# Per-tile normalisation ahead of layer 1, a later start of GpSimd's third-group split, and moved fill matmuls in a two-block transformer kernel

**Trace summary.** How to read it: one execution, slowest core, us unless ns; L and a number is a source line. 1 busy time by engine, 2 the same in 40 slices (tenths; PEclk the granted TensorE clock), 3 DMA queues, 4 the chain that set the end, 5 groups by cost and what they waited for, 6 DMA issues and landing times.

```text
span 151.2 us, 4035 instructions; the slowest of 8 cores (147.4 to 151.2 us)
## 1 busy us (share of the span) xinstructions
PE 130.4 (86%) x1167; PEld 73.8 (49%) x1167; DVE 95.1 (63%) x259; ACT 77.2 (51%) x147; POOL 63.4 (42%) x191
## 2 busy tenths in 40 slices
PE   5989989668988988897896999999878889779993
PEld 2245554323433333533443579665344556339882
DVE  0494768879798999896723434656888742333511
ACT  4412445468888888677870140533459974412400
POOL 7382779884662322235003783843377210022000
PEclk9999999999999999999999978999999999999999
DMA  4997211001111111101681000270000000000000
GB/s 110 161 248 257 67 52 40 17 20 26 22 28 26 24 26 28 22 17 26 192 232 36 31 27 5 36 276 7 0 2 0 4 0 4 2 0 4 0 0 20
DMA packets 7428, 7.93 MB, mean 52 GB/s; under 512 B 5364, under 2 KB 6154, under 8 KB 7118
## 3 DMA queue, kind: packets, MB, share of 16 engines
q1 hardware_dynamic: 7408, 7.68, 18.9%
HBM read 6.55 MB, written 0.07 MB: 44 GB/s over the span
## 4 chain that ended last, share of the span: by engine, by line
PE 57%; DVE 14%; issue 12%; POOL 8%; ACT 3%; DMA 3%; DVEq 1%; POOLq 0%; SPq 0%; ACTq 0%
PE ps L1067 7%; DVE nmx L751 5%; PE ps L1045 4%; PE ps L1135 4%; PE ps L1366 4%; PE ps L895 4%; PE ps L1023 3%; PE ps L1331 3%; DMA X<-in_x 3%; PE ps L1276 3%; PE ps L920 2%; ACT arena L541 2%; PE ps L1263 2%; PE ps L1334 2%; PE ps L1117 2%
## 5 line engine op out<-in xcount | busy, mean ns | idle before, releaser
L751 DVE TENSOR_REDUCE nmx<-ps 128x2 f32<-128x1024 f32 x32 | 38.3, 1219 | 4.4 <-PE ps L1023 4.1
L541 ACT ACTIVATE arena<-ps 128x512 f32<-128x512 f32 x64 | 34.7, 595 | 10.2 <-PE ps L1045 8.4
L895 PE MATMUL ps<-warm 128*128 128x512 bf16 x69 | 21.8, 424 | 2.4 <-DVE warm L683 1.6
L1067 PE MATMUL ps<-arena,vS 128*32 128x256 f32 x256 | 16.9, 384 | 1.1 <-DVE o_tok L719 0.6
L1045 PE MATMUL ps<-qmT,kqT 64*128 64x256 bf16 x128 | 12.6, 271 | 3.1 <-ACT arena L541 3.1
L369 POOL CAST qk<-nmx 128x2 bf16<-128x2 f32 x32 | 6.2, 193 | 20.1 <-DVE nmx L751 19.4
L1023 PE MATMUL ps<-kqT 64*128 64x512 bf16 x64 | 12.6, 385 | 0.7 <-DVE kqT L709 0.5
L318 POOL TENSOR_TENSOR rstd<-ve,minus_half 128x2 f32<-128x2 f32 (+1 forms) x7 | 4.9, 698 | 19.1 <-DVE ve L631 19.1
L895 PEld LDWEIGHTS ps<-warm 128*128 128x128 bf16 x69 | 6.8, 108 | 11.0 <-issue 8.6
L1067 PEld LDWEIGHTS ps<-arena,vS 128*32 128x32 f32 x256 | 7.2, 109 | 7.0 <-issue 4.4
L832 DVE TENSOR_REDUCE nmx<-ps 128x2 f32<-128x1024 f32 x8 | 9.6, 1216 | 0.5 <-PE ps L1249 0.5
(11 more groups left out here) (175 smaller groups left out, 241.7 us busy)
## 6 DMA issues: line engine op xcount, KB each, us to landing
w<-in_w_e SPq DMA_DIRECT2D x1, 1296.0 KB, 8.7
w_m<-in_w SPq DMA_DIRECT2D x1, 1152.0 KB, 5.8
w_m<-in_ada_cols SPq DMA_DIRECT2D x1, 870.0 KB, 10.3
qmT<-qk SPq DMA_TRANSPOSE x32, 2.3
wq_m<-in_wqkv SPq DMA_DIRECT2D x2, 216.0 KB, 8.6
w_tail<-in_w_tails SPq DMA_DIRECT2D x2, 153.3 KB
arena<-in_ada_cols SPq DMA_DIRECT2D x1, 290.0 KB, 6.3
X<-in_x SPq DMA_DIRECT2D x1, 288.0 KB, 4.1
```

The lines of the kernel that those rows point to most:

```text
L541: act.activation(prob0[:, g % NPROB, 2 * (n % 2) + hh, 2 * cp:2 * cp + 2, :].rearrange("p c q -> p (c q)"), ps[:, EX_BANK + v % NEX, :], A ...
L751: v.tensor_reduce(nmx[:, k, :], ps[:, b:b + 2, :], AX.X, ALU.max, negate=True).then_inc(a0["m_max"], 1)
L895: mm(ps[:, bank, :], warm[:, 0:P], warm[:, :], start=True, stop=True)
L1067: last = mm(ps[RG * h:RG * (h + 1), PV_BANK[g], 0:SU], vS[:, hg, c, h, :], prob0[:, g % NPROB, h, c, :], start=(c == 0), stop=(c == T - 1) ...
```

**Starting point.**

| what | value |
|---|---|
| measured, median of 3 | 151.61 us |
| profiled execution, its time | 152.75 us |
| its span on the slowest core (core 6) | 151.2 us |
| PE busy | 130.4 us (86%) |
| DVE busy | 95.1 us (63%) |
| ACT busy | 77.2 us (51%) |
| POOL busy | 63.4 us (42%) |
| fill matmuls (L895) | 69, 21.8 us |
| layer 1's row maxima (L832) | 8 of 1.216 us |
| chain that ended last | PE 57%, DVE 14%, issue 12%, POOL 8% |

**Task.**

```python
# layer 0
mod = silu(c) @ ada_w + ada_b                      # shifts, scales, gates
h = modulate(layer_norm(x, ln1_w, ln1_b), sh_msa, sc_msa)
x = x + g_msa * attention(h, wq, wk, wv, wo, wo_b)
h = modulate(layer_norm(x, ln2_w, ln2_b), sh_mlp, sc_mlp)
x = x + g_mlp * (gelu(h @ fc1_w + fc1_b) @ fc2_w + fc2_b)
# layer 1
q, k, v = modulate(ln(x), sh_msa, sc_msa) @ w_qkv + b_qkv
x = x + g_msa * (softmax(q @ k.T / 3) @ v @ w_proj + b_proj)
xn = modulate(ln(x), sh_mlp, sc_mlp)
cw = top2_softmax(xn @ w_gate)                     # 4 experts
x = x + g_mlp * sum_e cw[e] * (gelu(xn @ w1[e] + b1[e]) @ w2[e] + b2[e])
```

**Change tried.** It splits the second unit of norm 2 into two units of one tile, stores hT and hR by token column, and moves the variance of tile 2 ahead of tile 3's residual. VectorE splits head group 1 in one go for all tiles, after group 0's last keys; GpSimd starts group 2 when VectorE has split both of its groups. TensorE transposes the maxima ahead of the exponentials' scores of the pair before, and fill matmuls are added, moved and taken out.

```diff
@@ -47,8 +47,10 @@
 
 
 CB_BANK, GATE_BANK = 5, (3, 7)
-Z_BANK = ((6, 7), (3, 3), (1, 3), (1,))
-ZT_BANK = ((0, 1), (2, 6), (0, 2), (2,))
+Z_BANK = ((6, 7), (3, 3), (1, 3, 2), (1,))
+ZT_BANK = ((0, 1), (2, 6), (0, 7, 1), (2,))
+
+NORM_UNITS = ((range(0, 2), range(2, 4)), (range(0, 2), range(2, 4)), (range(0, 2), range(2, 3), range(3, 4)), (range(1),))
 QKV_BANK = ((2, 0, 6, 1), (6, 5, 4, 0))
 V0_BANK = (4, 5)
 KQ0_BANK = (7, 6, 4, 5, 7, 6, 7, 7)
@@ -120,8 +122,8 @@
 
         X = sb("X", [P, T, D])
         z = sb("z", [P, T, 2 * P])
-        hT = sb("hT", [P, U, SU])
-        hR = sb("hR", [P, U, SU])
+        hT = sb("hT", [P, S])
+        hR = sb("hR", [P, S])
         qk32 = sb("qk32", [P, 2, NHG, T, GW])
         qk = sb("qk", [P, 2, NHG, T, G4, PW], bf16)
 
@@ -263,7 +265,10 @@
             eng.tensor_tensor(kd[:, :, 4], kr, kd[:, :, 2], ALU.subtract).then_inc(sem_, 1)
 
         def norm_tiles(n, u):
-            return range(u * TU, (u + 1) * TU) if n < 3 else range(1)
+            return NORM_UNITS[n][u]
+
+        def columns_of(n, u):
+            return slice(NORM_UNITS[n][u].start * P, NORM_UNITS[n][u].stop * P)
 
         @block.sync
         def _(sp):
@@ -442,9 +447,12 @@
                 gate_products(i)
             rstd_of(2, 1)
             tails_normalised(2, 1)
+            pool.wait_ge(ln[2]["zr"], TU + 1)
+            rstd_of(2, 2)
+            tails_normalised(2, 2)
             pool.wait_ge(s["qk_ev"], 2 * T)
 
-            pool.wait_ge(a1["spv"], 1 + NSPLIT * NHV[1] + NSPLIT_K)
+            pool.wait_ge(a1["spv"], 1 + NSPLIT_K + NSPLIT * NHV[1])
             split_group(pool, a1["spp"], 0, 2, range(1), range(T), sp_p)
             pool.wait_ge(a1["spp"], NSPLIT)
             g3 = (pool, a1["spp"], NSPLIT, 3, range(1), range(T), sp_p)
...
@@ -567,6 +575,7 @@
             for t in range(TU):
                 qk_out(1, t)
             modulate(2, 1)
+            modulate(2, 2)
             for t in range(TU, T):
                 qk_out(1, t)
             for t in range(T):
...
@@ -796,12 +805,15 @@
             residual_ffn(2)
             tile_sums(2, 2)
             tile_variance(2, 2)
+            variance_eps(2, 1)
             residual_ffn(3)
             tile_sums(2, 3)
             tile_variance(2, 3)
-            variance_eps(2, 1)
+            variance_eps(2, 2)
             normalise(2, 1)
+            normalise(2, 2)
             tails(2, 1)
+            tails(2, 2)
 
             def outputs1(g0, n):
                 v.wait_ge(a1["ot"], (1, 0, 2, 3)[g0])
@@ -814,11 +826,10 @@
 
             v.wait_ge(s["qk_ev"], T + TU)
             v.memset(qk[:, 0, :, 0, :, MXC:MXC + 2], 0.0).then_inc(a1["spv"], 1)
-            for hg in range(NHV[1]):
-                split_group(v, a1["spv"], 1 + NSPLIT * hg, hg, range(1), range(TU), sp_v[:, hg])
+            split_group(v, a1["spv"], 1, 0, range(1), range(TU), sp_v[:, 0])
             v.wait_ge(s["qk_ev"], 2 * T)
-            for hg in range(NHV[1]):
-                split_keys(v, a1["spv"], 1 + NSPLIT * NHV[1] + NSPLIT_K * hg, hg, range(TU, T), sp_v[:, hg])
+            split_keys(v, a1["spv"], 1 + NSPLIT, 0, range(TU, T), sp_v[:, 0])
+            split_group(v, a1["spv"], 1 + NSPLIT + NSPLIT_K, 1, range(1), range(T), sp_v[:, 1])
 
             def queries_less_max(n):
                 v.wait_ge(a1["qm_tr"], n + 1)
@@ -898,13 +909,13 @@
                 if n == 0:
                     pe.wait_ge(s["consts_in"], 16)
                 for k, t in enumerate(norm_tiles(n, u)):
-                    pe.wait_ge(ln[n]["z"], TU * u + k + 1)
+                    pe.wait_ge(ln[n]["z"], t + 1)
                     last = pe.transpose(ps[:, Z_BANK[n][u], k * P:(k + 1) * P], z[:, t, 0:P], idf[:, :])
                 last.then_inc(ln[n]["zt"], 1)
 
             def transpose_tails(n, u):
                 for k, t in enumerate(norm_tiles(n, u)):
-                    pe.wait_ge(ln[n]["zr"], TU * u + k + 1)
+                    pe.wait_ge(ln[n]["zr"], t + 1)
                     last = pe.transpose(ps[:, ZT_BANK[n][u], k * P:(k + 1) * P], z[:, t, P:2 * P], idf[:, :])
                 last.then_inc(ln[n]["ztr"], 1)
 
...
@@ -1185,16 +1196,20 @@
             up_main(0, range(1))
             outputs_to_tokens0(7)
             project_first_heads0(1)
+            keep_warm(4, 1)
             transpose_last_heads0(1)
             up_main(0, range(1, 2))
+            keep_warm(4, 1)
             project_last_heads0(1)
             up_main(0, range(2, NM0 - 1))
             pe.wait_ge(s["wf_in"], 48)
             up_tails(0, UP_ORDER)
             up_main(0, range(NM0 - 1, NM0))
             up_tails(0, (NM0 - 1,))
+            keep_warm(4, 1)
             transpose_main(1, 1)
             transpose_tails(1, 1)
+            keep_warm(4, 1)
             pe.wait_ge(s["gated"], GATED0)
             pe.wait_ge(s["ones_h"], 1)
             down(0)
@@ -1211,20 +1226,24 @@
             pe.wait_ge(s["wt1_in"], 16 * TU)
             project_main(1, 0)
             project_tails(1, 0)
-            keep_warm(7, 4)
+
+            keep_warm(1, 1)
             transpose_main(2, 1)
             transpose_tails(2, 1)
-            keep_warm(7, 3)
-            project_main(1, 1)
-            project_tails(1, 1)
-            keep_warm(1, 8)
+            keep_warm(0, 1)
+            transpose_main(2, 2)
+            transpose_tails(2, 2)
+            for u in (1, 2):
+                project_main(1, u)
+                project_tails(1, u)
+            keep_warm(7, 8)
 
             def transposes_kq1(n):
                 hg, pp, _ = pair_of(n)
                 if hg >= NHV[1]:
                     pe.wait_ge(a1["spp"], NSPLIT * (hg - NHV[1] + 1))
                 else:
-                    pe.wait_ge(a1["spv"], 1 + NSPLIT * NHV[1] + NSPLIT_K * (hg + 1))
+                    pe.wait_ge(a1["spv"], 1 + NSPLIT_K + NSPLIT * (hg + 1))
                 if n >= 4:
                     pe.wait_ge(a1["kq_ev"], 1 if n == 4 else n)
                 for kq, tn in ((1, T), (0, 1)):
@@ -1299,9 +1318,9 @@
             for n in range(NPAIR):
                 if n + 2 < NPAIR:
                     max_scores1(n + 2)
+                transposes_qm1(n)
                 if n:
                     exp_scores1(n - 1)
-                transposes_qm1(n)
                 if n + 4 < NPAIR:
                     transposes_kq1(n + 4)
                 if n in PV1_STEP:
@@ -1312,7 +1331,7 @@
             keep_warm(2, 2)
             group_outputs1(3)
             outputs_to_tokens1(2, 1)
-            keep_warm(2, 1)
+            keep_warm(2, 2)
             pe.wait_ge(a1["on"], 4)
             pe.transpose(ps[0:GD, OT_BANK[1][0], 0:P], o_tok[:, 0, 0:GD], idf[:, :]).then_inc(s["heads_tr"], 1)
             outputs_to_tokens1(3, 1)
...
```

More of the change, by code:

```diff
@@ L482, in modulate @@
                 act.wait_ge(ln[n]["zt"], u + 1)
-                act.activation(hT[:, u, 0:w], ps[:, Z_BANK[n][u], 0:w], ACT.Identity,
+                act.activation(hT[:, columns_of(n, u)], ps[:, Z_BANK[n][u], 0:w], ACT.Identity,
                                scale=ab_a[:, n, 0:1], bias=ab_b[:, n, 0:1]).then_inc(ln[n]["h"], 1)
@@ L654, in tails @@
                 v.wait_ge(ln[n]["ztr"], u + 1)
-                v.tensor_scalar(hR[:, u, 0:w], ps[:, ZT_BANK[n][u], 0:w], ab_a[:, n, 1:2], ab_b[:, n, 1:2],
+                v.tensor_scalar(hR[:, columns_of(n, u)], ps[:, ZT_BANK[n][u], 0:w], ab_a[:, n, 1:2], ab_b[:, n, 1:2],
                                 ALU.mult, ALU.add).then_inc(ln[n]["r"], 1)
@@ L661, in modulate_main @@
                 v.wait_ge(ln[n]["zt"], u + 1)
-                v.tensor_scalar(hT[:, u, 0:w], ps[:, Z_BANK[n][u], 0:w], ab_a[:, n, 0:1], ab_b[:, n, 0:1],
+                v.tensor_scalar(hT[:, columns_of(n, u)], ps[:, Z_BANK[n][u], 0:w], ab_a[:, n, 0:1], ab_b[:, n, 0:1],
                                 ALU.mult, ALU.add).then_inc(ln[n]["h"], 1)
@@ L919, in project_main @@
                     k0 = 0 if l == 0 or t == 0 else D
-                    mm(ps[:, QKV_BANK[l][t], k0:c1], hT[:, u, (t % TU) * P:(t % TU + 1) * P], wq_m[:, l, k0:c1],
+                    mm(ps[:, QKV_BANK[l][t], k0:c1], hT[:, t * P:(t + 1) * P], wq_m[:, l, k0:c1],
                        start=True, stop=False)
@@ L929, in project_tails @@
                     g = RG * (t % TU)
-                    mm(ps[:, QKV_BANK[l][t], k0:c1], hR[g:g + KT_, u, (t % TU) * P:(t % TU + 1) * P],
+                    mm(ps[:, QKV_BANK[l][t], k0:c1], hR[g:g + KT_, t * P:(t + 1) * P],
                        w_tail[g:g + KT_, W_QKV[l] + k0:W_QKV[l] + c1], start=False, stop=True, tile_position=(g, 0)).then_inc(s["qkv_mm"], 1)
@@ L934, in project_values @@
                 for t in range(T):
-                    mm(ps[:, V0_BANK[t % TU], (t // TU) * D:(t // TU + 1) * D], hT[:, t // TU, (t % TU) * P:(t % TU + 1) * P], wq_m[:, 0, 2 * D:3 * D],
+                    mm(ps[:, V0_BANK[t % TU], (t // TU) * D:(t // TU + 1) * D], hT[:, t * P:(t + 1) * P], wq_m[:, 0, 2 * D:3 * D],
```

(16 more changed lines are left out.)

**Effect.** Run time went up by 2.0%.

The changed kernel takes 154.53 us (median of 4 runs, 154.43 to 155.8), beside 151.73 us for the kernel before (4 runs): a ratio of 1.0198, 95% interval 1.0151 to 1.0244. The forecast was 150.4 us.

A forecast was written before the change was run, and what follows sets the result against it. Two stretches decide: TensorE's clock dip near 88 us and the chain behind the FFN through keys, GpSimd's splits and scores. Terms -1.5 x 0.55, +0.3, +0.2, -0.6 gave about -0.9 us; likeliest, dip gone, 150.4 us, range 149.0 to 152.1.

The forecast's parts named there:

- GpSimd's late start gives back the 1 us won: 0 to +0.4 us: Layer 1's head-group splits: GpSimd waits for both VectorE groups, cancelling the keys' 1 us gain; 0 to +0.4 us at 116 us.
- a sooner first maximum: VectorE's first row maximum in layer 1 could start near 109.1 us instead of 110.29 us.
- a later GpSimd: GpSimd's third-group split was put at 108.9 us, 0.5 us after 108.40 us, and takes 2.8 us.
- The way it named for a slower kernel, 152.1 us: Dip stays on the slowest core; fills and GpSimd's late start, 0.4 us each and more, outweigh the new order.
- The fills lift the low clock near 88 us, worth 1.5 us, 55% likely: Fill matmuls in idle time ahead of the down-projection lift TensorE's clock dip on the slowest core: 1.5 us, 55%.
- The fills' own cost, put at 0.3 us: Two of four fills stand before and between transposes on the chain: up to 0.4 us, +0.3 us in the sum.
- Together 150.4 us: Whole kernel: the likeliest case, with the dip near 88 us gone; the weighted sum was about -0.9 us.
- its terms (-1.5, +0.3, +0.2 and -0.6 us): Whole-kernel sum: -1.5 (x 0.55) clock, +0.3 fills, +0.2 GpSimd's later start, -0.6 order of transposes and scores.
- The last keys land 1.0 us sooner, as tile 3 no longer holds tile 2 back: Behind the FFN: keys' last copy, at 106.74 us, lands 1.0 us sooner; five fills go, one tile's normalisation left last.
- The new order of transposes and scores saves 0.6 us: Layer 1 attention: transposing maxima ahead of the exponentials' scores removes VectorE waits and about 0.5 us of chain; -0.6 us.
- VectorE's short waits: Waits like that of 0.45 us ahead of a copy, which the new order of transposes and scores would take away.

**Why the prediction was wrong.**

**The main cause.** GpSimd now begins the third head group's split only when VectorE has split both of its own groups, and GpSimd's parts of the first row maximum queue behind that split. TensorE, which needs them for the first transposed maximum, stands idle for 1.58 us instead of 0.28 us, on every core, and within the wait or up to 2.6 us behind it its granted clock falls from 1.00 to 0.50 (of the two levels 2.4 and 1.2 GHz, the lower) for 3.4 to 10.2 us. With only GpSimd's start moved back ahead of VectorE's second group, that wait fell to 0.4 us at most, all eight cores kept the clock in that stretch, and the kernel took 151.75 us beside 151.72 us for the kernel before. With GpSimd as late as in the change and seven fill matmuls in the gap the clock stayed up too, and the ratio to the kernel before was 1.0053 in place of 1.0198. So of the 2%, about 0.5% is the late start itself and about 1.4% the clock, each known to about half a per cent. The kernel before with the late start alone waited 1.16 us and came to 1.0064, with a low clock on five of eight cores.

The Trainium skill, page "TensorE: Matmul & The Clock Gate", section "A second HAM failure mode: psum-queue depth-cycling", tells of a kernel in which TensorE idles briefly between groups of matmuls, often enough to swing between the two levels. The trace agrees that short idle times can be enough: on the slowest core the longest wait was 1.58 us, but over the 4 us from 108 us TensorE was busy for only 1.77 us. It shows one fall on each core in this stretch, not a swinging back and forth.

**"GpSimd's late start gives back the 1 us won: 0 to +0.4 us."** This step failed twice. The delay was seen, but its size was wrong: with the clock at full, the stretch from the first of layer 1's projections to the output projection took 32.7 us with the late start and 31.85 us with GpSimd early, 0.85 us more. GpSimd was expected to start its split 0.5 us later than before. It started 1.24 us later, counted from the first of layer 1's projections (9.75 against 8.51 us), since the keys, whose last copy VectorE's splits wait for, did not land 1.0 us sooner as forecast but 0.2 us. And the prediction never asked what TensorE does while it waits. It forecast both ends of the new gap (a sooner first maximum, a later GpSimd) and priced the clock at 88 us, but did not ask for the clock behind this gap. The way it named for a slower kernel, 152.1 us, also held the old low clock at 88 us and no new one.

**"The fills lift the low clock near 88 us, worth 1.5 us, 55% likely."** The mechanism was right: in the profile of the changed kernel no core was low there, and with the four fills taken out of it two cores were. Over all profiles, 7 of 24 cores are low near 88 us in the three kernels without the fills, and none of the 37 read in the five with them. The gain was mis-sized: with these fills alone in the kernel before, the ratio was 0.9995. The time is that of the slowest of eight cores, and a core can lose clock elsewhere: in the kernel before, two of the five cores with a low clock in mid-kernel had it at 128 to 134 us. That such losses took the gain is likely but not shown, as only one run of the kernel with the fills alone has a trace. The fills' own cost, put at 0.3 us, was about 0.1 us: cores at full clock span 148.74 us on average with them and 148.66 us without.

**"Together 150.4 us."** The sum does not give this figure. With the low clock gone its terms (-1.5, +0.3, +0.2 and -0.6 us) come to -1.6 us, or 150.0 us from 151.6 us, and with the first weighted by 55% to -0.9 us, or 150.7 us. Neither is near what was measured, 154.53 us.

**"The last keys land 1.0 us sooner, as tile 3 no longer holds tile 2 back."** They landed 0.2 us sooner, counted from the first of layer 1's projections (6.62 against 6.85 us), and the first maximum 0.4 us sooner (10.00 against 10.40 us). Before, both tiles' projections ran together:

```profile
104.31 1.18 PE L920 MATMUL ps<-wq_m,hT 128*128 128x288 f32 x4
105.43 0.75 PE L930 MATMUL ps<-w_tail,hR 17*128 17x288 f32 x4
```

After, tile by tile:

```profile
100.98 0.72 PE L931 MATMUL ps<-wq_m,hT 128*128 128x288 f32 x2
101.63 0.75 PE L941 MATMUL ps<-w_tail,hR 17*128 17x288 f32 x2
102.31 0.75 PE L931 MATMUL ps<-wq_m,hT 128*128 128x288 f32 x2
102.99 0.75 PE L941 MATMUL ps<-w_tail,hR 17*128 17x288 f32 x2
```

The tails of one tile take 0.75 us, as long as those of two did. In all the two tiles take 2.76 us (100.98 to 103.74) in place of 1.87 us (104.31 to 106.18), which eats most of what the split norm and the fewer fills had won (the second unit's projections begin 3.47 us behind the first in place of 4.42 us). The two tiles' tails lie in different row groups of the array. The Trainium skill, page "TensorE: Matmul & The Clock Gate", section "Part 3: Packing small matmuls — row/col tiling", says that such matmuls run at the same time in one array, and the trace agrees (four in 0.75 us side by side, two in 0.75 us alone).

**"The new order of transposes and scores saves 0.6 us."** The sign was wrong. The transposed maximum waits for VectorE and GpSimd, and the scores of the pair before, which were ready, now stand behind it in TensorE's queue. With GpSimd early the stretch from the first projection to the output projection was 31.85 us in the new order and 31.45 us in the old one. The exponentials waited for those scores: ScalarE's idle time ahead of them was 2.0 us in the new order and 1.4 us in the old one. VectorE's short waits, which the prediction counted as gain, were not on that path. In the time of the whole kernel the orders can't be told apart (ratios to the kernel before of 0.9994 and 0.9998).

**What to carry to other kernels.**

When a change hurries one engine and holds back another, look at the engine that waits for both and write down its new idle time: here a wait of 1.6 us, in a stretch that was thinly filled already, was followed by a half clock that cost up to 2.6 us more. If the late start is wanted, fill the gap: seven fill matmuls did not delay the transpose behind them and gave back 1.4 of 2 per cent. And before work is split into smaller units, check what ran side by side in the larger one.

A time that does not move can hide two effects. With GpSimd early, the changed kernel had fewer core spans that lost clock (14 of 72, beside 63 of 168 before), but the cores at full clock took 148.8 us in place of 148.2 us, and the kernel came out at a ratio of 0.9994.

**What the runs showed of the hardware.**

The same wait did not cost every core the same. All eight cores of the changed kernel waited 1.57 to 1.60 us, and their stretch from first projection to output projection took from 33.17 to 35.35 us, since the half clock lasted from 3.4 to 10.2 us. With the change's four early fills taken out, one core of eight waited 1.57 us as well and kept its clock, with a stretch of 32.7 us. In the kernel before with the late start, waits of 1.16 us cost the clock on five cores and not on three. What decides it for a core wasn't tried.

GpSimd and VectorE slow each other. With GpSimd started beside VectorE's second group, VectorE's split of it took 2.54 us (104.81 to 107.35 us) in place of 1.72 us (105.40 to 107.12 us) alone, and GpSimd's split of the third group 3.11 us (105.03 to 108.14 us) in place of 2.72 us (107.26 to 109.98 us). Not every instruction is slower: VectorE's last one took 0.30 us either way. One of them, a subtraction, with GpSimd beside it (core 0):

```profile
105.34 0.56 DVE L236 TENSOR_TENSOR sp_v<-qk 128x144 f32<-128x144 f32 x1
```

and without it, in the changed kernel (core 1):

```profile
105.93 0.31 DVE L236 TENSOR_TENSOR sp_v<-qk 128x144 f32<-128x144 f32 x1
```

A cast of VectorE's (128x288, f32 to bf16) took 0.59 us in place of 0.31 us.

The Trainium skill, page "GPSIMD Engine Reference", section "8. Key points", says that GpSimd shares its SBUF interfaces with VectorE, and that instructions of VectorE with two SBUF inputs contend with it. The trace agrees: the subtraction has two, and takes 0.56 us in place of 0.31 us. The late start spares VectorE those 0.8 us, and the first maximum comes 0.35 us sooner for it (10.00 against 10.35 us from the first projection), but GpSimd's own queue is what the next step waits for.
